# Mixture-of-experts block on one Trainium2 core: the past batch's result added two pairs earlier, and the next routing weights made in fewer VectorE steps

## The chip, the cores and the metric

One core of a Trainium2 chip runs the whole program, all of it in float32. The metric is the device time of one execution in microseconds (us), as the median of the runs. Engines are named as in the profile: PE is TensorE (matmuls; PEld is its loading of weights), DVE is VectorE, ACT is ScalarE, POOL is GpSimd, SP is SyncE, whose queue starts the transfers.

## The reference

The input is 8 batches of 512 tokens of 128 values. A first half (layer norm, modulation, a short recurrent scan and a gate) makes x1. The second half is what matters here:

```python
h = layernorm(x1) * (1 + cb) + sb
scores = softmax(h @ classifier.T)                 # 40 experts: 32 real, 8 "zero"
idx = top_k(scores + correction_bias, 6)
w_full = scatter(scores[idx] * 2.5)                # 512 x 40, zero where not chosen
zero_w = w_full[:, 32:].sum(axis=-1)               # one weight for the 8 zero experts
out = h * zero_w
for e in range(32):
    out += w_full[:, e] * ((silu(h @ Wg[e].T) * (h @ Wu[e].T)) @ Wd[e].T)
result = x1 + gb * out
```

## The kernel before

The first 110 us or so make x1 for all batches and split the expert weights into a high and a low part, so that a float32 product becomes three matmuls (helper `split_product`, L1281 to L1283). Then the batches go one after the other through `experts(c, ...)`, a function that each engine has in a version of its own. It loops over 16 pairs of experts; two experts of inner width 64 fill the 128 rows. The order of work within a pair is written out by hand for each engine, and the engines meet only in semaphores.

For each pair p of batch c, TensorE does the gate product, the up product (3 matmuls of 128x512 each) and the down product of a pair 5 earlier (3 more, `down_product`). The gate product waits until the silu of pair p-2 is done, the up product until `weigh` of pair p-4 is done, since they reuse PSUM banks. ScalarE takes the silu (L654) and the high part of the weighed activation (L647, act_hi). VectorE multiplies silu and up product (`take_up`, L1001) and, two pairs later, multiplies by the routing weights (`weigh`, L1009). GpSimd subtracts to get the low part (L496, act_lo), right behind the high part.

Between these pairs lies other work, put at fixed pairs:

- The past batch's result. At pair 5 VectorE takes the finished sum of the down products out of PSUM (`leave_down`, L988); at pair 8 TensorE transposes it (L1300) into PSUM bank 7, `PREP_B`; `finish` (L994) adds x1 and writes `out_sb`, and its semaphore `out_ready` lets SP start the output transfer. Before the change `finish` stands ahead of pair 10's `take_up`.
- The next batch's routing weights, on VectorE. Softmax pieces at pairs 4 and 7 (L923 to L937), the eight largest at pair 7 (`prepare_top`, L944), marking of the six chosen at pair 8 (`prepare_mark`, L950 to L954), then `prepare_chosen` (L959, behind pair 8's `take_up`), `prepare_weights` at pair 9 (L964, L966) and `prepare_zero` behind pair 9's `take_up` (L971). `scaled` is score times 2.5, made in two parts, L942 and L952.
- At pair 11 TensorE turns the weights around (L1277, eight short matmuls into bank 7). It waits for `weight_done` (from L971) and for `out_ready` (from L994), because it overwrites the bank that `finish` reads. ScalarE copies the result out (L642), SP writes it to DRAM (`kept_w`) and reads it back spread over the partitions (`spread_weights`), one transfer pair for each group of four pairs, and once for the zero experts' row.

VectorE's steps within the routing chain hand over to each other by a counting semaphore: `mark` raises it and `after(n)` waits for n * PRE plus the steps marked so far, so PRE is the number of marked steps a batch.

Of the kernel before, what the change touches and what calls it, by code (L numbers as in the profile page):

```python
# [28 lines left out]
ALU = mybir.AluOpType  # L29
ACT = mybir.ActivationFunctionType  # L30
AX = mybir.AxisListType.X

P = 128
EPS = 1e-5
TOP_K = 6
ROUTE_SCALE = 2.5
# [3 lines left out]
def adaln_block(nc, x, ln_gamma, ln_beta, A, C, w_delta, b_delta, w_in, b_in, w_gate, b_gate,  # L40
# [3 lines left out]
    NT = T // P  # L44
# [3 lines left out]
    E_T = classifier.shape[0]  # L48
    E_R = down.shape[0]
# [7 lines left out]
    with ExitStack() as ctx:  # L57
        def sb(name, shape, dt=F32):
            return ctx.enter_context(nc.sbuf_tensor(name, shape, dt))
# [102 lines left out]
        GROUP = 4  # L162
# [21 lines left out]
        esum = sb("esum", [P, NT])  # L184
        erec = sb("erec", [P, NT])
        score = sb("score", [P, NT, E_T])
        scaled = sb("scaled", [P, NT, E_T])
        biased = sb("biased", [P, NT, E_T + 2])
        marked = sb("marked", [P, NT, E_T + 2])
        top8 = sb("top8", [P, NT, 8])  # L190
        chosen = sb("chosen", [P, NT, E_T])
        weight = sb("weight", [P, NT, E_T])
        zero_w = sb("zero_w", [P, NT])
        act_hi = sb("act_hi", [P, 4, 512], F32R)
        act_lo = sb("act_lo", [P, 4, 512], F32R)

# [148 lines left out]
        @block.sync  # L345
        def _(sp):
            sp.dma_start(wmod_sb[:, :], wmod).then_inc(in_wmod, 16)
            for k in range(4):
                sp.dma_start(x_all[:, 2 * k:2 * k + 2, :, :].rearrange("p b j d -> p (b j) d"),
                             x[2 * k:2 * k + 2].rearrange("b (j p) d -> p (b j) d", p=P)).then_inc(in_x if k else in_x0, 16)  # L350
            sp.dma_start(gb_col[:, 0:1], ln_gamma.unsqueeze(1)).then_inc(in_affine, 16)
            sp.dma_start(gb_col[:, 1:2], ln_beta.unsqueeze(1)).then_inc(in_affine, 16)
            sp.wait_ge(w_pad_done, 1)
            sp.dma_start(w_pad[:, W_PAD:W_PAD + S], w_delta).then_inc(in_w, 16)
            sp.dma_start(w_pad[:, W_PAD + S:W_PAD + 2 * S], w_in).then_inc(in_w, 16)
            sp.dma_start(small[:, 0:S], A).then_inc(in_small, 16)
            sp.dma_start(small[:, S:S + P], C).then_inc(in_small, 16)
            sp.dma_start(small[:, S + P:S + P + 1], b_delta.unsqueeze(1)).then_inc(in_small, 16)
            sp.dma_start(small[:, S + P + 1:S + P + 2], b_in.unsqueeze(1)).then_inc(in_small, 16)
            sp.dma_start(wg_sb[:, :], w_gate).then_inc(in_late, 16)  # L360
            sp.dma_start(bg3[:, :], b_gate.unsqueeze(0).broadcast_to([3, P])).then_inc(in_late, 16)
            sp.dma_start(cls_sb[:, :], classifier).then_inc(in_late, 16)
            sp.dma_start(route_bias_sb[:, :], route_bias.unsqueeze(0).broadcast_to([P, E_T])).then_inc(in_late, 16)
            for e2 in range(2):
                for gu in range(2):
                    sp.dma_start(gu_raw[e2 * INNER:(e2 + 1) * INNER, gu, :, :], gu_view[e2, gu]).then_inc(in_gu, 16)
            sp.dma_start(dn_raw[:, :, :], down.rearrange("e h i -> h e i")).then_inc(in_dn, 16)

            def leave(c):

                sp.wait_ge(out_ready, c + 1)
                sp.dma_start(out_tiles[bass.ds(c, 1)].rearrange("a p j d -> p (a j) d"), out_sb[:, :, :]).then_inc(out_dma, 16)

            def spread_weights(n, par):

                sp.wait_ge(weight_t_done, n + 1)
                sp.dma_start(kept_w[par], weight_t).then_inc(weight_kept, 16)
                sp.wait_ge(weight_kept, (n + 1) * 16)
                for g in range(PAIRS // GROUP):
                    wait(sp, act_done, (n - 1) * PAIRS + GROUP * (g + 1))  # L380
                    for e2 in range(2):
                        one = kept_w[par, GROUP * 2 * g:GROUP * 2 * (g + 1), :].rearrange("(k e2) n -> e2 k n", e2=2)[e2]
                        sp.dma_start(route_w[g][e2 * INNER:(e2 + 1) * INNER, :, :],
                                     one.unsqueeze(0).broadcast_to([INNER, GROUP, 512])).then_inc(in_route[g], 16)
                    if g == 0:
                        wait(sp, zero_done, n)
                        sp.dma_start(zero_rep, kept_w[par, E_R:E_R + 1, :].broadcast_to([P, 512])).then_inc(in_zero, 16)

            spread_weights(0, 0)
            spread_weights(1, 1)  # L390
            for i in range(0, (B - 2) // 2):
                leave(i * 2)
                spread_weights(i * 2 + 2, 0)
                leave(i * 2 + 1)
                spread_weights(i * 2 + 3, 1)
            leave(B - 2)
            leave(B - 1)
            sp.wait_ge(out_dma, 16 * B)
# [284 lines left out]
        def _(dve):  # L683
            v = nc.vector
# [193 lines left out]
                dve.wait_ge(more_v, 1)  # L878


            PRE = 11
            at = [0]

            def mark(ins):

                at[0] += 1
                ins.then_inc(pre_chain, 1)

            def after(n):

                dve.wait_ge(pre_chain, n * PRE + at[0])

# [46 lines left out]

            def prepare_top(n):  # L940
                after(n)
                v.tensor_scalar_mul(scaled[:, :, 0:E_R], score[:, :, 0:E_R], ROUTE_SCALE)  # L942
                for j in range(NT):
                    last = v.max(top8[:, j, :], biased[:, j, 0:E_T])  # L944
                mark(last)

            def prepare_mark(n):

                after(n)
                mark(v.memset(top8[:, :, TOP_K:8], LOW))  # L950
                after(n)
                v.tensor_scalar_mul(scaled[:, :, E_R:E_T], score[:, :, E_R:E_T], ROUTE_SCALE)  # L952
                for j in range(NT):
                    last = v.match_replace(marked[:, j, :], top8[:, j, :], biased[:, j, :], GONE)  # L954
                mark(last)
# [5 lines left out]
            def prepare_weights(n):  # L961
                after(n)
                wait(dve, weight_mm, n)
                mark(v.tensor_tensor(weight[:, :, :], chosen[:, :, :], scaled[:, :, :], ALU.mult))  # L964
                after(n)
                mark(v.tensor_reduce(zero_w[:, :], weight[:, :, E_R:E_T], AX, ALU.add))  # L966


            def prepare_zero(n):
                after(n)  # L970
                v.tensor_copy(weight[:, :, E_R], zero_w[:, :]).then_inc(weight_done, 1)  # L971
                assert at[0] == PRE, at[0]

            def zero_experts(c, par):
# [36 lines left out]
            def experts(c, par, has_prev, has_next, has_two):  # L1011
                for p in range(PAIRS):
                    q = c * PAIRS + p
                    if has_prev and p == LAG:
                        leave_down(c - 1, 1 - par)
                    if not has_prev and p == LEAD:
                        take_up(q, p)
                    if p >= LEAD:
                        weigh(q - LEAD, p - LEAD, c)
                    elif has_prev:  # L1020
                        weigh(q - LEAD, PAIRS + p - LEAD, c - 1)
                    if p == 4:
                        zero_experts(c, par)
                    if has_next and p == 7:
                        prepare_sum(c + 1)
                        prepare_scores(c + 1)
                    if has_next and p == 8:
                        prepare_mark(c + 1)
                    if has_next and p == 9:
                        prepare_weights(c + 1)  # L1030
                    if has_prev and p == 10:
                        finish(c - 1)
                    if has_two and p == 11:
                        prepare_stats(c + 2)
                    if has_prev or p != LEAD:
                        take_up(q, p)
                    if has_next and p == 4:
                        at[0] = 0
                        prepare_shift(c + 1)
                    if has_two and p == 6:  # L1040
                        prepare_v(c + 2)
                    if has_next and p == 7:
                        prepare_top(c + 1)
                    if has_next and p == 8:
                        prepare_chosen(c + 1)
                    if has_next and p == 9:
                        prepare_zero(c + 1)
                    if has_two and p == 11:
                        prepare_moments(c + 2)

# [19 lines left out]
            prepare_mark(0)  # L1070
            prepare_chosen(0)
            prepare_weights(0)
            prepare_zero(0)
            experts(0, 0, False, True, True)
            for i in range(0, (B - 4) // 2):
                experts(i * 2 + 1, 1, True, True, True)
# [299 lines left out]
```

## Time and profile before

| | |
|---|---|
| Time, median of 3 runs | 444.71 us (442.04 to 447.39) |
| Time of the profiled execution | 441.94 us |
| Span of its trace | 440.2 us |
| PE busy | 389.3 us (88%) |
| DVE busy | 314.5 us (71%) |
| ACT busy | 246.5 us (56%) |
| POOL busy | 244.1 us (55%) |
| Mean granted clock of PE | 0.953 |

The span runs from the first to the last instruction in the trace; the execution's own time is longer by 1.7 us. Busy shares are means over a start-up, eight batches and an end, so a single batch has to be read for itself. Matmuls overlap in the trace: a 128x512 matmul has a length of about 0.40 us, while the next one starts 0.23 us behind it.

### The profile page before, as it was taken

The numbers are of one execution on the slowest core, as the hardware profiler recorded it, in microseconds if no ns is written. First come the engines' busy times: TensorE is split into PE (matmuls) and PEld (weight loads), VectorE is DVE, ScalarE is ACT, GpSimd is POOL, SyncE is SP. The second block draws the span as 40 slices with busy tenths as digits, with TensorE's granted clock in tenths as the row PEclk, the third lists the DMA queues.
The fourth block names the chain that finished last, engine by engine and source line by source line (L and its number), as shares of the span: only waits on it lengthen the run. The fifth ranks groups of instructions, "written<-read, shape, count | busy, mean of one in ns | idle before, by whom it ended". The sixth has DMA issues, their size and how long they took to land.

```text
span 440.2 us, 6265 instructions
## 1 busy us (share of the span) xinstructions
PE 389.3 (88%) x1817; PEld 298.4 (68%) x1817; DVE 314.5 (71%) x791; ACT 246.5 (56%) x464; POOL 244.1 (55%) x271
## 2 busy tenths in 40 slices
PE   8385469999739999989989998998999899989995
PEld 6332158765438788768868786886878687768883
DVE  5997956526436966986697779569867956876663
ACT  4797125434526486465746656764756476555552
POOL 5687960004035575575567656655755666466562
PEclk9779859999958999999999999999999899999999
DMA  8890000000099099049407912970792199049500
GB/s 229 142 157 1 0 0 1 0 1 0 8 223 182 8 200 206 1 117 221 101 26 172 210 31 73 211 154 7 170 210 53 31 212 194 1 110 219 109 24 25
DMA packets 33738, 44.47 MB, mean 101 GB/s; under 512 B 2397, under 2 KB 15904, under 8 KB 33704
## 3 DMA queue, kind: packets, MB, share of 16 engines
q1 hardware_dynamic: 33688, 44.07, 47.8%
q8 instruction: 15, 0.25, 0.3%
q14 instruction: 19, 0.16, 0.1%
q10 hardware_dynamic: 16, 0.00, 0.0%
HBM read 41.43 MB, written 2.64 MB: 100 GB/s over the span
## 4 chain that ended last, share of the span: by engine, by line
PE 54%; DVE 21%; ACT 9%; issue 8%; DMA 4%; POOL 2%; SPq 1%; POOLq 0%; DVEq 0%; ACTq 0%
PE bank L1281 14%; PE bank L1283 13%; PE bank L1282 13%; DVE gu_raw L1009 5%; PE bank L1181 2%; DVE bank L1001 2%; PE bank L1202 2%; ACT h_all L539 2%; ACT xn_all L547 2%; PE bank L1277 2%; PE bank L1218 2%; DMA x_all<-in_L_attn_x_dram 2%; ACT L654 2%; DMA x_all<-kept_w 2%; PE bank L1265 1%
## 5 line engine op out<-in xcount | busy, mean ns | idle before, releaser
L496 POOL TENSOR_TENSOR act_lo<-gu_raw,act_hi 128x512 fp32r<-128x512 f32 x127 | 164.9, 1303 | 129.2 <-ACT act_hi L647 128.9
L1001 DVE TENSOR_TENSOR bank<-gu_raw,bank 128x512 f32<-128x512 f32 x128 | 88.4, 691 | 73.2 <-ACT gu_raw L654 38.3
L647 ACT ACTIVATE act_hi<-gu_raw 128x512 fp32r<-128x512 f32 x128 | 80.5, 629 | 74.6 <-DVE gu_raw L1009 73.2
L1281 PE MATMUL bank<-h_hi,w_hi 128*128 128x512 f32 x256 | 106.1, 414 | 8.4 <-DVE gu_raw L1009 8.3
L654 ACT ACTIVATE gu_raw<-bank 128x512 f32<-128x512 f32 x128 | 75.4, 590 | 56.6 <-PE bank L1283 56.5
L1282 PE MATMUL bank<-h_lo,w_hi 128*128 128x512 f32 x256 | 102.5, 401 | 0.0
L1283 PE MATMUL bank<-h_hi,w_lo 128*128 128x512 f32 x256 | 102.5, 400 | 0.0
L1281 PEld LDWEIGHTS bank<-h_hi,w_hi 128*128 128x128 f32 x256 | 49.1, 192 | 22.2 <-DVE gu_raw L1009 9.2
L1283 PEld LDWEIGHTS bank<-h_hi,w_lo 128*128 128x128 f32 x256 | 48.8, 191 | 11.8
L1282 PEld LDWEIGHTS bank<-h_lo,w_hi 128*128 128x128 f32 x256 | 49.1, 192 | 9.9
L1281 PE MATMUL bank<-act_hi,w_hi 128*128 128x512 f32 x128 | 52.1, 407 | 0.7 <-POOL act_lo L496 0.6
L1283 PE MATMUL bank<-act_hi,w_lo 128*128 128x512 f32 x128 | 51.1, 399 | 0.0
L1282 PE MATMUL bank<-act_lo,w_hi 128*128 128x512 f32 x128 | 50.9, 397 | 0.0
L1281 PEld LDWEIGHTS bank<-act_hi,w_hi 128*128 128x128 f32 x128 | 24.3, 190 | 9.8 <-DVE gu_raw L988 2.6
L1009 DVE TENSOR_TENSOR gu_raw<-bank,x_all 128x512 f32<-128x512 f32 x32 | 21.8, 683 | 9.6 <-DMA x_all<-kept_w 9.6
L1283 PEld LDWEIGHTS bank<-act_hi,w_lo 128*128 128x128 f32 x128 | 24.3, 190 | 6.0
L1282 PEld LDWEIGHTS bank<-act_lo,w_hi 128*128 128x128 f32 x128 | 24.3, 190 | 5.5
L590 ACT ACTIVATE H<-bank 128x128 f32<-128x128 f32 x24 | 9.6, 401 | 28.7 <-PE bank L1218 20.4
L479 POOL TENSOR_TENSOR ve<-mv,eps 128x4 f32<-128x4 f32 x8 | 1.6, 201 | 41.9 <-DVE mv L911 41.9
L1101 PE MATMUL bank<-zero_bf 128*128 128x512 bf16 (+1 forms) x71 | 21.8, 401 | 1.0 <-DVE zero_bf L694 1.0
L839 DVE TENSOR_TENSOR h_in<-H,scan_in 128x128 f32<-128x128 f32 x21 | 9.1, 432 | 18.1 <-ACT H L590 18.1
L1009 DVE TENSOR_TENSOR gu_raw<-bank,route_own 128x512 f32<-128x512 f32 x32 | 21.8, 684 | 0.0
(164 smaller groups left out, 588.1 us busy)
## 6 DMA issues: line engine op xcount, KB each, us to landing
x_all<-kept_w SPq DMA_DIRECT2D x16, 512.0 KB, 6.0
rows_room<-kept_w SPq DMA_DIRECT2D x16, 512.0 KB, 10.5
scan_in<-kept_w SPq DMA_DIRECT2D x16, 512.0 KB, 14.1
route_own<-kept_w SPq DMA_DIRECT2D x16, 512.0 KB, 14.1
x_all<-in_L_attn_x_dram SPq DMA_DIRECT2D x4, 512.0 KB, 6.6
gu_raw<-_L_ffn_gate_up_proj_dram SPq DMA_DIRECT2D x4, 512.0 KB, 9.4
rows_room<-kept_w SPq DMA_DIRECT2D x8, 256.0 KB, 7.2
out_dram<-dn_raw SPq DMA_DIRECT2D x8, 256.0 KB, 2.3
```

Source lines behind the costliest of these rows:

```text
L496: g.tensor_tensor(act_lo[:, p % 4, :], act4[:, p % 4, :], act_hi[:, p % 4, :].bitcast(F32), ALU.subtract).then_inc(lo_done, 1)
L539: done = a.activation(h_all[:, b, j, :], x_all[:, b, j, :], ACT.Identity, bias=mr[:, 0, par, j:j + 1], scale=rs[:, 0, par, j:j + 1])
L590: a.activation(H[:, k::SEG_LEN], bank[:, SCAN[n % 2], 0:COLS], ACT.Tanh).then_inc(step_h, 1)
L647: a.activation(act_hi[:, slot, :], act4[:, slot, :], ACT.Identity).then_inc(hi_done, 1)
L654: a.activation(silu_g[:, p % 2, :], bank[:, GATE_B[p % 2], :], ACT.Silu).then_inc(silu_done, 1)
L839: v.tensor_tensor(h_in[:, :], H[:, k::SEG_LEN], delta[:, k + 1::SEG_LEN], ALU.mult).then_inc(step_in, 1)
L1001: v.tensor_tensor(bank[:, UP_B[p % 4], :], silu_g[:, p % 2, :], bank[:, UP_B[p % 4], :], ALU.mult).then_inc(gated_done, 1)
L1009: v.tensor_tensor(act4[:, p % 4, :], bank[:, UP_B[p % 4], :], route_w[p // GROUP][:, p % GROUP, :], ALU.mult).then_inc(act_done, 1)
L1101: mm(to[:, 512 - cols:512], zero_bf[:, :], zero_bf[:, :].unsqueeze(1).broadcast_to([P, cols // P, P]), start=True, stop=True)
L1281: mm(dst, w_hi[:, which, pair, :], hi, start=first, stop=False)
L1282: mm(dst, w_hi[:, which, pair, :], lo, start=False, stop=False)
L1283: return mm(dst, w_lo[:, which, pair, :], hi, start=False, stop=last)
```

## The change

`finish(c - 1)` moves from pair 10, ahead of that pair's `take_up`, to pair 8, behind that pair's `take_up` and ahead of `prepare_chosen(c + 1)`. The tensor `scaled` and its two multiplies (L942, L952) go; `prepare_weights` multiplies score by 2.5 and by the choice in one `scalar_tensor_tensor`. The weight tensor has 41 columns: column 0 takes the zero experts' sum directly, and columns 1 to 40 the weights. So the copy L971 and `prepare_zero` go, and the sum itself raises `weight_done`. TensorE still turns columns 0 to 32, and the rows read back are shifted by one. PRE falls from 11 to 10.

```diff
-        scaled = sb("scaled", [P, NT, E_T])
-        weight = sb("weight", [P, NT, E_T])
-        zero_w = sb("zero_w", [P, NT])
+        weight = sb("weight", [P, NT, 1 + E_T])
...
-                        one = kept_w[par, GROUP * 2 * g:GROUP * 2 * (g + 1), :].rearrange("(k e2) n -> e2 k n", e2=2)[e2]
+                        one = kept_w[par, 1 + GROUP * 2 * g:1 + GROUP * 2 * (g + 1), :].rearrange("(k e2) n -> e2 k n", e2=2)[e2]
...
-                        sp.dma_start(zero_rep, kept_w[par, E_R:E_R + 1, :].broadcast_to([P, 512])).then_inc(in_zero, 16)
+                        sp.dma_start(zero_rep, kept_w[par, 0:1, :].broadcast_to([P, 512])).then_inc(in_zero, 16)
...
-            PRE = 11
+            PRE = 10
...
             def prepare_top(n):
                 after(n)
-                v.tensor_scalar_mul(scaled[:, :, 0:E_R], score[:, :, 0:E_R], ROUTE_SCALE)
...
                 mark(v.memset(top8[:, :, TOP_K:8], LOW))
                 after(n)
-                v.tensor_scalar_mul(scaled[:, :, E_R:E_T], score[:, :, E_R:E_T], ROUTE_SCALE)
...
             def prepare_weights(n):
                 after(n)
                 wait(dve, weight_mm, n)
-                mark(v.tensor_tensor(weight[:, :, :], chosen[:, :, :], scaled[:, :, :], ALU.mult))
+                mark(v.scalar_tensor_tensor(out=weight[:, :, 1:1 + E_T], in0=score[:, :, :], scalar=ROUTE_SCALE,
+                                            in1=chosen[:, :, :], op0=ALU.mult, op1=ALU.mult))
                 after(n)
-                mark(v.tensor_reduce(zero_w[:, :], weight[:, :, E_R:E_T], AX, ALU.add))
-
-
-            def prepare_zero(n):
-                after(n)
-                v.tensor_copy(weight[:, :, E_R], zero_w[:, :]).then_inc(weight_done, 1)
+                v.tensor_reduce(weight[:, :, 0], weight[:, :, 1 + E_R:1 + E_T], AX, ALU.add).then_inc(weight_done, 1)
...
                     if has_next and p == 9:
                         prepare_weights(c + 1)
-                    if has_prev and p == 10:
-                        finish(c - 1)
...
                     if has_next and p == 7:
                         prepare_top(c + 1)
+                    if has_prev and p == 8:
+                        finish(c - 1)
                     if has_next and p == 8:
                         prepare_chosen(c + 1)
-                    if has_next and p == 9:
-                        prepare_zero(c + 1)
```

## Rows read from the trace of the kernel before

**Rows 1.** Busy time by batch (stretch, length, PE, PEld, DVE, ACT, POOL, clock, DMA).

```profile
188.71:228.16 39.45, 37.70 (x177) 30.24 (x178) 30.48 (x72) 24.01 (x43) 24.76 (x22) 1.00 0.57 122
...
346.52:386.95 40.43, 38.62 (x169) 30.37 (x170) 29.91 (x71) 24.14 (x43) 23.60 (x21) 0.96 0.57 119
```

**Rows 2.** TensorE's waits, whole span (us in total, times, longest).

```profile
PE bank L1277 <- DVE dn_raw L994: 10.5, 6, 1.8
```

**Rows 3.** Timeline of TensorE around L1277, batch 0 and batch 2 (start, length).

```profile
148.85 0.40 PE L1283 MATMUL bank<-act_hi,w_lo 128*128 128x512 f32 x1
149.23 1.06 PE L1277 MATMUL bank<-ident,weight 128*33 128x128 f32 x8
...
226.02 0.40 PE L1283 MATMUL bank<-act_hi,w_lo 128*128 128x512 f32 x1
228.16 1.03 PE L1277 MATMUL bank<-ident,weight 128*33 128x128 f32 x8 [1.74 <-DVE dn_raw L994]
```

**Rows 4.** Timeline of VectorE, pairs 7 to 10 of batch 2.

```profile
219.98 0.72 DVE L942 TENSOR_SCALAR scaled<-score 128x128 f32<-128x128 f32 x1
220.62 0.49 DVE L944 MAX8 top<-biased 128x8 f32<-128x40 f32 x4
221.04 0.67 DVE L1009 TENSOR_TENSOR gu_raw<-bank,rows_room 128x512 f32<-128x512 f32 x1
...
221.76 0.18 DVE L952 TENSOR_SCALAR scaled<-score 128x32 f32<-128x32 f32 x1
221.85 0.09 DVE L954 MATCH_VALUE_LOAD marked<-top,biased 128x8 f32 x1
...
222.54 0.69 DVE L1001 TENSOR_TENSOR bank<-gu_raw,bank 128x512 f32<-128x512 f32 x1
223.13 0.91 DVE L959 TENSOR_TENSOR chosen<-marked,biased 128x160 f32<-128x160 f32 x1
223.97 0.68 DVE L1009 TENSOR_TENSOR gu_raw<-bank,rows_room 128x512 f32<-128x512 f32 x1
224.57 0.31 DVE L964 TENSOR_TENSOR weight<-chosen,scaled 128x160 f32<-128x160 f32 x1
224.91 0.19 DVE L966 TENSOR_REDUCE zero_w<-weight 128x4 f32<-128x32 f32 x1
...
225.61 1.21 DVE L971 COPY weight<-zero_w 128x4 f32<-128x4 f32 x1
...
227.34 0.68 DVE L994 TENSOR_TENSOR dn_raw<-bank,h_all 128x512 f32<-128x512 f32 x1
```

**Rows 5.** Timeline of GpSimd over the same stretch.

```profile
219.18 1.44 POOL L496 TENSOR_TENSOR act_lo<-gu_raw,act_hi 128x512 fp32r<-128x512 f32 x1 [0.82 <-ACT act_hi L647]
220.57 1.30 POOL L474 TENSOR_TENSOR h_all<-dn_raw,h_all 128x512 f32<-128x512 f32 x1
222.57 1.29 POOL L496 TENSOR_TENSOR act_lo<-gu_raw,act_hi 128x512 fp32r<-128x512 f32 x1 [0.69 <-ACT act_hi L647]
225.52 1.28 POOL L496 TENSOR_TENSOR act_lo<-gu_raw,act_hi 128x512 fp32r<-128x512 f32 x1 [1.65 <-ACT act_hi L647]
```

**Rows 6.** VectorE's groups by shape (busy us, mean ns of one, idle before).

```profile
L988 DVE SCALAR_TENSOR_TENSOR gu_raw<-bank,now_gb,dn_raw 128x512 f32<-128x512 f32 x8 | 5.9, 742 | 1.1 <-PE bank L1283 1.1
```

**Rows 7.** Timeline of TensorE: transposes of pair 8, first up matmul of pair 11.

```profile
219.53 0.60 PE L1300 MATMUL bank<-ident,gu_raw 128*128 128x128 f32 x4
...
224.86 0.39 PE L1281 MATMUL bank<-h_hi,w_hi 128*128 128x512 f32 x1
```

**Rows 8.** Timeline ahead of the first batch's weights.

```profile
113.55 0.17 DVE L971 COPY weight<-zero_w 128x4 f32<-128x4 f32 x1
...
116.28 1.06 PE L1277 MATMUL bank<-ident,weight 128*33 128x128 f32 x8
```

**Rows 9.** Busy time and granted clock of two stretches, columns as in rows 1.

```profile
348.00:349.00 1.00, 1.00 (x4) 0.72 (x4) 1.00 (x5) 0.96 (x3) 0.56 (x1) 0.50 0.26 78
392.00:424.00 32.00, 32.00 (x141) 25.86 (x140) 21.55 (x35) 17.05 (x31) 19.38 (x15) 1.00 0.71 148
```

More of the change, by code:

```diff
@@ L1072, in _ @@
             prepare_weights(0)
-            prepare_zero(0)
             experts(0, 0, False, True, True)
```

## The prediction, made before the change was run

> **What bounds the kernel now.** I read four views in this order.
>
> First the busy times by batch. In a steady batch TensorE is busy 37.70 of 39.45 us, VectorE 30.48, ScalarE 24.01 and GpSimd 24.76 [rows 1]. So TensorE sets the pace, and 1.75 us a batch is all that can come back without taking matmuls away.
>
> Second, TensorE's waits. The largest is at L1277, the product that transposes the next batch's weights: 10.5 us in 6 waits, all put down to VectorE's L994, which is `finish` [rows 2]. 10.5 / 6 = 1.75: this one wait is the whole hole in each batch. It stands at pair 11 of batches 1 to 6 (the second one is shown), between the last matmul of down_product, started at 226.02, and L1277 at 228.16 [rows 3]. Neighbouring 128x512 matmuls start 0.233 us apart, so without the wait L1277 would start at 226.02 + 0.23 = 226.25: 1.91 us a batch are lost, 0.17 more than the 1.74 of the row, which counts from a modelled end. L1277 waits for two things: weight_done (the copy L971) and out_ready (L994, which reads the PSUM bank that L1277 overwrites).
>
> Third, VectorE's own order in that stretch [rows 4]. The copy of four elements takes 1.21 us, from 225.61 to 226.82; then come weigh(8) (L1009, the weighing of pair 8, which the program does two pairs later) and `finish` at 227.34, done at 228.02. The 128-column L942 takes 0.72.
>
> Fourth, GpSimd beside it [rows 5]. Its operations end at 220.62, 221.87, 223.86 and 226.80. L942 ends at 220.70, L959 at 224.04 and the copy at 226.82: each ends just behind a GpSimd operation that was under way when it started. The same copy takes 0.17 us ahead of the first batch, where nothing of GpSimd runs beside it [rows 8]. So the copy is 0.17 us of work and about 1.0 us of waiting for GpSimd's 1.28 us subtraction.
>
> **The change, part by part** (times of the batch shown).
>
> *L942 goes.* VectorE then starts the max step at 219.98 in place of 220.62 and reaches weigh(6) at 220.40 in place of 221.04: 0.64 us earlier [rows 4]. The max reads one tensor in SBUF. The bound from below is that it waits for GpSimd as L942 did, and then nothing is saved here. I take 0.64. The Trainium skill (SBUF — State Buffer, Who interferes with whom) says that a VectorE instruction with at most one SBUF input, outside the two-port modes, does not contend with GpSimd, and that the loser of a contention blocks fully. L942's row agrees with the second half. By the first the saving is the whole 0.64, and weigh(7) gains a reserve; with a saving of 0 it has none, and rival A below would deserve some 0.2.
>
> *L952 goes*: 0.09 from its start to the next step's [rows 4]. The mark steps then run from about 221.11 to 221.80, and take_up(8) starts at 221.80 in place of 222.54.
>
> *`finish` moves to behind take_up(8).* Its price is one 128x512 step, 0.60 us from start to start (as between take_up(8) at 222.54 and L959 at 223.13). It waits for TensorE's transposes L1300 of pair 8, which end at 220.13 [rows 7]; VectorE comes to it at 222.39, so 2.26 us of cover. It also waits for the past output DMA, a whole batch old. Behind it stand L959 and weigh(7). SP's queue waits for out_ready ahead of the output DMA and then the next weights; that moves 4.4 us earlier (228.02 to 223.07) and delays nothing.
>
> *L959 (`chosen`)* would start at 222.99. GpSimd's act_lo(6) follows weigh(6) by 1.53 us (221.04 to 222.57 [rows 4, 5]), so it comes at 221.93 and ends at 223.21; `chosen` ends some 0.18 behind it, at 223.4. weigh(7) then starts at 223.3 in place of 223.97 and ends at 224.0. If the max step saves nothing, act_lo(6) stays at 222.57, `chosen` ends at 224.04 as before, and weigh(7) stays at 223.97. This matters: the up product of pair 11 starts its first matmul at 224.86 [rows 7] and needs weigh(7), done today at 223.97 + 0.6 = 224.6: hardly 0.2 us to spare.
>
> *The multiply becomes one instruction of two scalars.* No row shows this form on 128x160 SBUF operands. L964 takes 0.31; with a scalar in front the 128x512 form takes 742 ns [rows 6] against 0.69 for the plain product at 222.54, so +0.05: I take 0.36. Upper bound: it starts beside a GpSimd operation and waits it out, +1.28. GpSimd's act_lo(7) begins 1.55 behind weigh(7), thus at 224.9, and the multiply runs from 223.9 to 224.3, so I expect no collision.
>
> *The sum writes column 0 and releases TensorE itself; the copy goes.* Its time is that of L966, 0.19. weight_done falls at 224.5 in place of 226.82. TensorE wants it at about 226.0, when it would load the weights: 1.5 us of cover, more than the 1.28 bound. VectorE then does take_up(9), and weigh(8) ends near 225.9 in place of 227.4. TensorE needs that for the up product of pair 12, at 226.25 + 1.0 + 0.7 = 227.9: 2 us of cover.
>
> **The sum.** Both releases of L1277 come before 226.02, so TensorE never stops there. The six waits of 10.5 us are worth 10.5 + 6 x 0.17 = 11.5 from start to start. Batch 0 has no `finish`: L1277 starts at 149.23, 0.38 behind its predecessor's start where 0.23 would do [rows 3], and the copy was its last release: 0.15. In the start-up the copy ends at 113.72 and L1277 comes at 116.28 for reasons of its own [rows 8]: nothing. One more term: the batch from 346.52 to 386.95 took 40.43, 0.98 over its neighbours, and its granted clock is 0.96 [rows 1]. The clock stood at 0.50, its lower level of 1.2 GHz, soon after the wait that ends at 346.52, and at 1.00 in a stretch where TensorE is fed without a stop [rows 9]. With the wait gone this goes too: 0.98. Total 11.5 + 0.15 + 0.98 = 12.6. The rest of the batch keeps its relative times, as VectorE waits for TensorE in it and moves along.
>
> The profiled execution took 441.94 us (span 440.2 and 1.7 around it): 441.94 - 12.6 = 429.3. The median of the runs, 444.71, is 2.8 above it. If those 2.8 stay, the median becomes 432.1; if they are more such falls of the clock behind the six waits, 429.3. I predict the middle, **430.7 us**. A measurement of this kernel can tell about 1% from no change.
>
> **The rivals.**
>
> *A, the moved step makes weigh(7) late.* If `chosen` starts just behind the start of act_lo(6), it waits all of it: 222.99 + 1.28 + 0.19 = 224.46, weigh(7) ends at 225.07, and the up product of pair 11, whose weight load is due some 0.23 ahead of 224.86, stops for about 0.45. Six batches: 2.7 us, 433.4 from 430.7. For it speaks the thin margin of today; against it that act_lo(6) is tied to weigh(6) and comes 1 us too early.
>
> *B, the weights stay late.* If the sum into column 0 were held as the copy was, weight_done would stay at 226.8, L1277 would start near 227.0 and keep 0.75 of its 1.91. Six batches: 4.5 us, and a clock fall may stay: 435.2 to 436.2. Against it: L966 ran beside no GpSimd operation and will again.
>
> *C, slower: the clock.* Without its six pauses TensorE is fed for 300 us on end. If the granted clock then fell to its lower level now and then, as at 348 us [rows 9], each 128x512 matmul would take up to twice its 0.23, some 0.2 more (an estimate, from the half clock). 12.6 us of gain are eaten by 63 such matmuls, about 27 us at that level; with 60 us of it the time is 444.7 - 12.6 + 28 = 460. Against it: the stretch from 392 to 424 us is fully fed at 1.00 [rows 9].
>
> *D, nothing*: the wait is replaced by one for another thing at the same place, 444.7. The covers worked out above (2.3, 1.5 and 2 us) speak against it.
>
> **How the numbers follow.** Forecast 0.83; A 0.08; B 0.04; C 0.03; D 0.02. Range: the lowest and highest run shown less 12.6 are 429.4 and 434.8; below that, 2 us for a run without any clock loss after start-up; above, A added to the median that keeps its 2.8, 434.8, with a little over: **427.5 to 435.5**. Faster by over 1%: 0.95 (forecast, A, B); within 1%: 0.02; slower by over 1%: 0.03.
>
> **What the profile after would show.** The wait of L1277 gone from TensorE's list, and batches of about 37.55 us. `finish` behind the take_up of pair 8, with no idle time ahead of it. `chosen` still stretched by GpSimd, but ending before 223.5 of this batch's scale; the multiply near 0.36, the sum near 0.19, no copy. Granted clock 1.00 in all the batches behind the first. Wrong would be: a wait at the up product of pair 11 (A), one at L1277's successor on the sum (B), granted clock below 1.00 inside the batches (C).

## The result, and the profile after

The changed kernel takes 429.11 us (median of 10 runs, 428.42 to 430.06), the kernel before 444.70 in the same session (440.59 to 447.39). The ratio is 0.967, with a 95% interval of 0.964 to 0.971. That is 15.6 us less, and the spread of the runs shrinks from 6.8 to 1.6 us. Ratios, here and below, leave out runs over 1.5% above the fastest of the same kernel, while medians and ranges hold all runs. The profiled execution took 428.26 us, its span is 426.5.

The list of TensorE's waits over the whole span (total, times, longest) begins:

```profile
PE bank L1153 <- ACT xn_all L545: 9.7, 6, 3.6
PE bank L1270 <- DVE gu_raw L1001: 8.3, 1, 8.3
```

The first line of [rows 2], the wait for `finish`, is gone without a successor; the weights' product, now L1266, is nowhere in the list. The 8.3 us are the wait for the very first routing weights, in batch 0. The busy times by batch (columns as in [rows 1]) answer to [rows 1]:

```profile
148.14:185.82 37.68, 37.68 (x177) 30.29 (x178) 27.78 (x69) 23.85 (x43) 24.45 (x22) 1.00 0.64 128
185.82:223.50 37.68, 37.68 (x178) 30.28 (x178) 28.15 (x69) 24.14 (x43) 24.75 (x22) 1.00 0.60 128
...
336.52:373.29 36.77, 36.77 (x170) 29.32 (x170) 27.26 (x67) 23.80 (x42) 23.46 (x21) 1.00 0.62 131
```

TensorE is busy 37.68 of 37.68 us: there is no hole left in a steady batch. VectorE has 2.3 us less to do. The last of the three is shorter because no product for a second next batch stands in it.

VectorE's timeline of pairs 7 to 10 of batch 2 answers to [rows 4]:

```profile
217.04 0.50 DVE L941 MAX8 top<-biased 128x8 f32<-128x40 f32 x4
217.46 0.68 DVE L1001 TENSOR_TENSOR gu_raw<-bank,rows_room 128x512 f32<-128x512 f32 x1
...
218.89 0.69 DVE L993 TENSOR_TENSOR bank<-gu_raw,bank 128x512 f32<-128x512 f32 x1
219.48 0.69 DVE L986 TENSOR_TENSOR dn_raw<-bank,h_all 128x512 f32<-128x512 f32 x1
220.08 0.40 DVE L955 TENSOR_TENSOR chosen<-marked,biased 128x160 f32<-128x160 f32 x1
220.40 0.68 DVE L1001 TENSOR_TENSOR gu_raw<-bank,rows_room 128x512 f32<-128x512 f32 x1
221.00 0.31 DVE L960 SCALAR_TENSOR_TENSOR weight<-score,chosen 128x160 f32<-128x160 f32 x1
221.34 0.19 DVE L963 TENSOR_REDUCE weight<-weight 128x4 f32<-128x32 f32 x1
```

GpSimd beside it, and TensorE's transposes of pair 8, the last matmul of the down product and the weights' product, answer to [rows 5], [rows 7] and [rows 3]:

```profile
216.24 1.44 POOL L494 TENSOR_TENSOR act_lo<-gu_raw,act_hi 128x512 fp32r<-128x512 f32 x1 [0.83 <-ACT act_hi L645]
217.63 1.29 POOL L472 TENSOR_TENSOR h_all<-dn_raw,h_all 128x512 f32<-128x512 f32 x1
219.00 1.29 POOL L494 TENSOR_TENSOR act_lo<-gu_raw,act_hi 128x512 fp32r<-128x512 f32 x1
221.95 1.30 POOL L494 TENSOR_TENSOR act_lo<-gu_raw,act_hi 128x512 fp32r<-128x512 f32 x1 [1.65 <-ACT act_hi L645]
```

```profile
216.60 0.60 PE L1289 MATMUL bank<-ident,gu_raw 128*128 128x128 f32 x4
...
223.10 0.40 PE L1272 MATMUL bank<-act_hi,w_lo 128*128 128x512 f32 x1
223.43 1.06 PE L1266 MATMUL bank<-ident,weight 128*33 128x128 f32 x8
```

The transposes start at 216.60 here and at 219.53 before [rows 7], so 2.93 puts the two batches on one scale. On the scale of before, `chosen` starts at 223.01 (forecast 222.99) and ends at 223.41 (223.4), weigh(7) starts at 223.33 (223.3), the sum ends at 224.46 (224.5), and the weights' product starts at 226.36 (226.25). The max step takes 0.50 us (217.04 to 217.54), as before (0.49), though GpSimd's subtraction of 216.24 to 217.68 now covers it from start to end.

### The profile page after: what moved, and what is told of

The parts are those of the page before. It is cut to its first block, busy times and chain, and to the rows that moved or that the text cites. A ratio compares the mean times of both kernels' runs of the same rounds, so it can differ in the third digit from the quotient of the medians.

```text
span 426.5 us, 6241 instructions
## 1 busy us (share of the span) xinstructions
PE 386.2 (91%) x1817; PEld 296.4 (69%) x1817; DVE 298.7 (70%) x767; ACT 247.2 (58%) x464; POOL 244.1 (57%) x271
## 4 chain that ended last, share of the span: by engine, by line
PE 79%; ACT 6%; DVE 6%; DMA 4%; POOL 2%; issue 2%; SPq 1%; POOLq 0%; DVEq 0%; ACTq 0%
PE bank L1270 22%; PE bank L1272 21%; PE bank L1271 21%; PE bank L1170 3%; PE bank L1191 2%; ACT h_all L537 2%; ACT xn_all L545 2%; PE bank L1266 2%; DMA x_all<-in_L_attn_x_dram 2%; PE bank L1207 2%; DMA x_all<-kept_w 2%; PE bank L1254 2%; PE bank L1165 2%; DVE xn_all L799 1%; PE bank L1185 1%
## 5 line engine op out<-in xcount | busy, mean ns | idle before, releaser
L993 DVE TENSOR_TENSOR bank<-gu_raw,bank 128x512 f32<-128x512 f32 x128 | 88.5, 692 | 75.5 <-PE bank L1272 38.4
L1001 DVE TENSOR_TENSOR gu_raw<-bank,rows_room 128x512 f32<-128x512 f32 x32 | 21.7, 679 | 0.0
```

Of the source, the lines that this page charges most:

```text
L993: v.tensor_tensor(bank[:, UP_B[p % 4], :], silu_g[:, p % 2, :], bank[:, UP_B[p % 4], :], ALU.mult).then_inc(gated_done, 1)
L1001: v.tensor_tensor(act4[:, p % 4, :], bank[:, UP_B[p % 4], :], route_w[p // GROUP][:, p % GROUP, :], ALU.mult).then_inc(act_done, 1)
```

## The experiments

All are compared with the kernel before on the same chip: 443.1 us (7 runs) for the first four, 445.1 us (11 runs) for the last four.

**The move alone.** The kernel before with

```diff
-                    if has_prev and p == 10:
-                        finish(c - 1)
...
+                    if has_prev and p == 8:
+                        finish(c - 1)
                     if has_next and p == 8:
                         prepare_chosen(c + 1)
```

> The kernel before with finish moved to pair 8 alone; the two scaled multiplies and the copy stay. My theory: out_ready comes early, but the copy still ends near 226.8 on the scale of batch 2 before, so the weights' product starts near 227.0 in place of 228.16: batches of about 38.35 us in place of 39.45, 6.6 us in all plus what clock falls go with it, 433 to 438 us. Rival, the move carries the whole gain: batches of 37.7 and 429 to 430 us.

Measured: 432.6 us (432.3 to 433.6), ratio 0.980 (0.974 to 0.986). Its VectorE and TensorE around the weights' product of batch 2:

```profile
223.63 0.69 DVE L1001 TENSOR_TENSOR bank<-gu_raw,bank 128x512 f32<-128x512 f32 x1
224.23 1.21 DVE L971 COPY weight<-zero_w 128x4 f32<-128x4 f32 x1
```

```profile
187.29 1.06 PE L1277 MATMUL bank<-ident,weight 128*33 128x128 f32 x8 [0.45 <-DVE weight L971]
225.49 1.06 PE L1277 MATMUL bank<-ident,weight 128*33 128x128 f32 x8 [0.46 <-DVE weight L971]
```

The batches are 38.20 us long (225.49 - 187.29; forecast 38.35). The wait has changed its owner: from `finish` to the copy, which still takes 1.21 us, and 0.46 us of it stays. The move alone doesn't carry the whole gain. The time lies just below the range expected (433 to 438), probably because the clock gave back more than I had counted (below).

**The shorter chain alone.** The changed kernel with `finish` put back:

```diff
-                    if has_prev and p == 8:
-                        finish(c - 1)
...
                         prepare_weights(c + 1)
+                    if has_prev and p == 10:
+                        finish(c - 1)
```

> The changed kernel with finish put back ahead of pair 10's take_up; one multiply, sum in column 0, no copy. My theory: VectorE saves 1.75 us ahead of finish, which ends near 226.25, and the weights' product starts 0.14 behind it, at 226.4: just where it starts in the changed kernel, so 37.7 to 37.8 us a batch and 429 to 431 us. Rival, the move is needed: at least half of the wait stays, batches over 38.5, over 434 us.

Measured: 429.4 us (429.1 to 429.6), ratio 0.973 (0.967 to 0.978). TensorE's weights' products of batches 2, 5 and 6:

```profile
224.03 1.03 PE L1266 MATMUL bank<-ident,weight 128*33 128x128 f32 x8
...
337.02 1.05 PE L1266 MATMUL bank<-ident,weight 128*33 128x128 f32 x8
374.13 1.03 PE L1266 MATMUL bank<-ident,weight 128*33 128x128 f32 x8 [0.29 <-DVE dn_raw L986]
```

Batches of 37.67 us, as in the changed kernel. Only batch 6, which has less work on TensorE ahead of that place, shows a rest of 0.29 us. So the shorter chain would have done nearly everything without the move; together they overshoot, as the hole has only one size.

**The copy as a sum over one element.** The kernel before with

```diff
-                v.tensor_copy(weight[:, :, E_R], zero_w[:, :]).then_inc(weight_done, 1)
+                v.tensor_reduce(weight[:, :, E_R], zero_w[:, :].unsqueeze(2), AX, ALU.add).then_inc(weight_done, 1)
```

> The kernel before with the copy of four elements made by a tensor_reduce over one element each; same place, same data, same waits. Theory that the copy stands for GpSimd's operation: the instruction takes under 0.25 us in place of 1.21, finish ends 1.0 us earlier, batches of about 38.4 us, 434 to 439 us. Rival, the 1.2 us come from the place or the semaphores and not from the kind of instruction: it takes 1.2 us again and the time stays at 442 to 447.

Measured: 433.0 us (432.2 to 434.3), ratio 0.981 (0.976 to 0.987). VectorE's group of this line (busy us, mean ns of one), in this kernel and, in the second fence, in the kernel with the move alone, where it is still a copy:

```profile
L971 DVE TENSOR_REDUCE weight<-zero_w 128x4 f32<-128x4 f32 x8 | 1.2, 156 | 0.0
```

```profile
L971 DVE COPY weight<-zero_w 128x4 f32<-128x4 f32 x8 | 8.7, 1082 | 0.0
```

In this kernel's batch 2 the sum starts inside GpSimd's subtraction, where the copy stood:

```profile
222.67 1.29 POOL L496 TENSOR_TENSOR act_lo<-gu_raw,act_hi 128x512 fp32r<-128x512 f32 x1 [1.65 <-ACT act_hi L647]
222.77 0.16 DVE L971 TENSOR_REDUCE weight<-zero_w 128x4 f32<-128x4 f32 x1
```

Same data, same place and same waits as the copy of 1.21 us in [rows 4], and 0.16 us. (The mean of 1082 ns has the short copy ahead of batch 0 in it.) The second explanation (place or semaphores) is out. Batches are 38.37 us long (forecast 38.4). This edit of one instruction alone brings 10 us by the medians (8 by the ratio), where the whole change brings 15.6 (14.5 by its ratio). The Trainium skill (SBUF — State Buffer, Who interferes with whom) states just this difference, that a copy can use the pair of ports shared with GpSimd and a reduction on trn2 cannot; the two rows agree.

**The two scaled multiplies left out, copy and `finish` kept.** The kernel before with

```diff
-                v.tensor_scalar_mul(scaled[:, :, 0:E_R], score[:, :, 0:E_R], ROUTE_SCALE)
...
-                v.tensor_scalar_mul(scaled[:, :, E_R:E_T], score[:, :, E_R:E_T], ROUTE_SCALE)
...
-                mark(v.tensor_tensor(weight[:, :, :], chosen[:, :, :], scaled[:, :, :], ALU.mult))
+                mark(v.scalar_tensor_tensor(out=weight[:, :, :], in0=score[:, :, :], scalar=ROUTE_SCALE,
+                                            in1=chosen[:, :, :], op0=ALU.mult, op1=ALU.mult))
```

> The kernel before without the two scaled multiplies (score times 2.5 times the choice in one instruction); copy and finish stay. Theory: weigh(7) comes 0.64 us earlier, the copy is still held by GpSimd's next subtraction, which also comes 0.64 earlier, so finish gains 0.65: batches of 38.8 us, 437 to 441 us. Rival, the max step takes over the wait of the large multiply: nothing moves, 39.45 us a batch.

Measured: 436.0 us (435.2 to 437.1), ratio 0.987 (0.981 to 0.993). The copy and GpSimd's subtraction beside it:

```profile
224.26 1.23 DVE L970 COPY weight<-zero_w 128x4 f32<-128x4 f32 x1
```

```profile
224.17 1.30 POOL L496 TENSOR_TENSOR act_lo<-gu_raw,act_hi 128x512 fp32r<-128x512 f32 x1 [1.65 <-ACT act_hi L647]
```

Both moved together, the copy is held as long as ever (it ends at 225.49, the subtraction at 225.47), and the batches are 38.82 us (forecast 38.8). The max step didn't take over the wait. The time is 1 us below the range expected here and in the kernel before this one, and a little less below it with the move alone. In the traces of the three kernels the granted clock is 1.00 throughout batches 1 to 6, so the falls of the clock seem to go when the pause gets shorter; one trace and four runs of each don't prove it.

**The wait filled.** The kernel before with zeros multiplied on TensorE where it stands:

```diff
+                    if has_prev and has_next and p == 11:
+                        pe.wait_ge(silu_done, q)
+                        keep_warm(bank[:, GATE_B[(p + 1) % 2], :], 7)
                     if has_next and p == 11:
                         prepare_weights(c + 1)
```

> The kernel before with seven matmuls of zeros put on TensorE into the gap ahead of the weights' product of batches 1 to 6 (into the bank of the next gate product, behind the silu that frees it). Nothing else moves, so the batches keep their 39.45 us. Theory that the pauses bring the falls of the clock: no fall behind them, the runs spread by under 2 us, at the changed kernel's 429.1 + 6 x 1.77 = 439.7 us, 439 to 441. Rival, the falls come whatever TensorE does there: median 443 to 445 and a spread of 6 us or more, as before.

Measured: 439.8 us (439.1 to 440.4), ratio 0.989 (0.983 to 0.995), where before has 445.1 (440.6 to 447.1). The weights' products stand 39.46 us apart, and the last is the one that was 40.43 before [rows 1]:

```profile
227.04 1.03 PE L1277 MATMUL bank<-ident,weight 128*33 128x128 f32 x8 [0.22 <-DVE dn_raw L994]
266.49 1.03 PE L1277 MATMUL bank<-ident,weight 128*33 128x128 f32 x8 [0.21 <-DVE dn_raw L994]
...
345.41 1.03 PE L1277 MATMUL bank<-ident,weight 128*33 128x128 f32 x8 [0.21 <-DVE dn_raw L994]
384.29 1.03 PE L1277 MATMUL bank<-ident,weight 128*33 128x128 f32 x8 [0.27 <-DVE dn_raw L994]
```

The last of these stretches, with its granted clock (columns as in [rows 1]):

```profile
345.41:384.29 38.88, 38.60 (x176) 29.82 (x177) 29.94 (x71) 24.02 (x43) 23.55 (x21) 1.00 0.60 124
```

Nothing but useless work was added, and the steady batches are as long as before. Yet the kernel is 5.3 us faster by the medians (4.8 by the ratio, whose interval lies wholly below 1), and its spread is 1.3 us in place of 6.5. The 11 runs of the kernel before bear it out: their mean granted clock is 0.942 in those of 447 us, 0.953 in those of 442, and 0.955 and 0.959 in the two below 441. So the pauses brought the falls of the clock, more in one run and fewer in another.

**The first load's wait filled.** The changed kernel with

```diff
                     gate_product(c, par, p)
+                    if not has_prev and p == 4:
+                        keep_warm(bank[:, DOWN_B, :], 36)
                     wait(pe, act_done, q - 3)
```

> The changed kernel with 36 matmuls of zeros in batch 0, while TensorE waits 8.3 us for the first routing weights. Theory: the clock stays at its upper level from 127 to 137 us, where it is 0.65 on average now, and batch 0 gets 3 to 5 us shorter: 424 to 426.5 us. Rival, the zeros don't hold the clock or hold up the up product behind them: 429 us or more.

Measured: 427.1 us (426.7 to 427.8), ratio 0.961 (0.955 to 0.967): better than both kernels, by 2.0 us against the changed one (428.4 to 430.1), and less than expected. First the changed kernel, then this one, busy times and granted clock in 2 us stretches behind the load (columns as in [rows 1]):

```profile
130.00:132.00 2.00, 2.00 (x8) 1.81 (x8) 1.88 (x5) 0.63 (x1) 2.00 (x2) 0.50 1.08 208
```

```profile
130.00:132.00 2.00, 2.00 (x10) 1.64 (x9) 1.97 (x4) 0.92 (x2) 2.00 (x2) 1.00 1.07 210
```

```profile
137.18 0.50 PE L1270 MATMUL bank<-h_hi,w_hi 128*128 128x512 f32 x1 [0.81 <-ACT gu_raw L652]
```

```profile
133.59 1.28 ACT L635 ACT_TABLE_LOAD   x1
134.88 0.34 ACT L635 ACTIVATE ex<-ls 128x160 f32<-128x160 f32 x1
135.24 1.28 ACT L652 ACT_TABLE_LOAD   x1
136.53 0.60 ACT L652 ACTIVATE gu_raw<-bank 128x512 f32<-128x512 f32 x1
```

The clock is held, as expected. But TensorE now runs ahead and then stands for the other engines, here 0.81 us for ScalarE's silu at 136.53, which comes behind the exponential of the next batch's softmax and two table loads of 1.28 us around it. From the first weights' product (pair 2 of batch 0) to the second one (its pair 11) it takes 30.99 us in place of 32.05: 1.1 us less. Where the other 0.9 us of the 2.0 between the medians come from isn't shown. That part of my theory, that the time at half clock was all on the path, fell.

**One more step of 0.6 us ahead of `finish`, and two more.** The changed kernel with the following edit, and with `range(2 ...)` in the second one; the last `finish` of the program is left as it is:

```diff
             def finish(c, extra=True):
...
+                for r in range(1 if extra else 0):
+                    v.tensor_tensor(spare[:, r, :], bank[:, PREP_B, :],
+                                    h_all[:, c, :, :].rearrange("p j d -> p (j d)"), ALU.add)
```

> The changed kernel with one more step of 0.6 us, a sum into a spare tensor, ahead of finish. It tests how much room weigh(7) has at the up product of pair 11. Theory: weigh(7) is in reserve by 0.6 us, so nothing stops: 429 to 429.7 us, batches of 37.7. Rival, the reserve is smaller, or GpSimd's subtraction is met: 431 us and over.

> The changed kernel with two more steps of 0.6 us ahead of finish. Theory: now weigh(7) is late for the up product of pair 11 by 0.5 to 0.6 us in six batches: batches of 38.2 us, 432 to 433 us, and the wait of TensorE stands at that up product and not at the weights' product. Rival, VectorE has room to spare: 429 to 430.

Measured: 429.1 us (428.2 to 430.1) with one, 432.0 us (431.8 to 432.9) with two. With one, the batches are 37.68 us, as in the changed kernel. With two, they are 38.08 us, and TensorE's timeline of pair 11 has a gap after the gate product, just where VectorE's weigh(7) (first line) ends, while the weights' product follows without one:

```profile
223.81 0.68 DVE L1005 TENSOR_TENSOR gu_raw<-bank,rows_room 128x512 f32<-128x512 f32 x1
224.01 0.40 PE L1276 MATMUL bank<-h_hi,w_lo 128*128 128x512 f32 x1
224.55 0.50 PE L1274 MATMUL bank<-h_hi,w_hi 128*128 128x512 f32 x1
...
225.81 0.40 PE L1276 MATMUL bank<-act_hi,w_lo 128*128 128x512 f32 x1
226.14 1.06 PE L1270 MATMUL bank<-ident,weight 128*33 128x128 f32 x8
```

The two matmuls at the gap start 0.54 us apart in place of 0.23, and the batch is 0.40 us longer (expected 0.5 to 0.6). So weigh(7) had over 0.6 us of room at the up product of pair 11 and under 1.2, and from there a late weigh(7) stops TensorE just where rival A put it.

## Why the prediction was right, and where it was off

The time fell in the range and on the side that was forecast. Point by point:

- *The wait of L1277 is the whole hole in a steady batch, and both its releases come early enough.* Shown: 39.45 us became 37.68, the wait is gone, and no other took its place.
- *The order of events on VectorE.* Shown to 0.04 us, with the interaction with GpSimd: weigh(6) comes earlier, so does act_lo(6), and `chosen` is held for 0.1 us only where it was held for 0.6.
- *The copy's 1.21 us are a wait for GpSimd.* It was argued from ends that coincide; the copy written as a sum shows it, and so does the copy that moved together with its subtraction.
- *Sizes of single steps.* The multiply with a constant in front takes 0.31 us and not 0.36. The nearest row [rows 6] reads its scalar from memory; the plain multiply would have been the better neighbour.
- *The worth of a wait* was put at 1.91 us and measured 1.78 in five of the six batches (39.45 against 37.67 or 37.68). The weights' product starts 0.33 us behind its predecessor even without a wait, and not 0.23. In the last of the six it was worth 2.11: the batch with the wait filled takes 38.88 us and the changed kernel's 36.77, as there is less work on TensorE ahead of that place. Together that makes 11.0 us, not 11.5. In batch 0 the same 0.33 leaves 0.05 of the 0.15.
- *The clock term was mis-sized*, by far the largest error. In the profiled trace it was worth 1.55 us, not 0.98: I compared the batch that ends at 386.95 with its neighbours, but with the wait filled and a clock of 1.00 it takes only 38.88 us in place of 40.43. Over the runs it is worth 5.3 us (445.1 against 439.8 with the wait filled). At 1.55 us for one fall that would be three to four falls in a median run, an estimate, as the kernel before has a single trace. The prediction carried 0.98 and half of the 2.8 us by which the median stood above the profiled run, 2.4 in all.

11.0 us for the waits and 5.3 for the clock make 16.3, against 15.6 measured in another set of runs. The first term of the forecast was 0.5 too large and the second 2.9 too small, so that 430.7 came within 1.6 us is in part luck. In the two traces alone 12.6 of the 13.7 us between the spans lie in batches 1 to 6: 5 x 1.78 + 2.11 + 1.55. The other 1.2 lie ahead of batch 0's weights' product at pair 11 (149.23 against 148.07) and aren't attributed to the change: in the traces of the kernels here, leaving aside the one with zeros in batch 0, it starts between 147.5 and 150.0, with and without the change.

Rivals: A's place is real, but it is reached only with two more steps of 0.6 us, and in the changed kernel `chosen` (220.08) doesn't meet the start of act_lo(6) (219.00). B (the sum held as the copy was) is out: L963 takes 0.19. C (the fully fed clock falls) is out: 1.00 in all six batches of the trace, and runs that spread by 1.6 us; it is the pauses that cost the clock. D is out.

What stays open: why one pause of 1.75 us is followed by a fall and the next, equal one is not. The kernels with a wait of 0.46 us left (the move alone), 0.67 (the copy as a sum) and 1.10 (no scaled multiplies) spread by 1.4, 2.1 and 1.9 us and show no fall in their traces, but four runs of each are too few to say that a shorter pause never brings one.

## What to carry to other kernels

When the binding engine has one hole per iteration, list everything that releases it; here the shorter chain alone filled nearly all of it (429.4 us) and the move alone most of it (432.6), and their sum could not exceed it. Price a pause of TensorE with what the clock loses behind it, and read that price from many runs, not from one trace: a wide spread of equal runs is a hint by itself. Before shortening a chain on VectorE, look for tiny instructions with long durations that end together with one of GpSimd.

## What the runs showed of the hardware

A copy of 128x4 values takes 1.21 us on VectorE when it starts inside a 1.28 us subtraction of GpSimd, and the same values moved by a one-element reduction take 0.16. The six pauses cost 11.0 us by themselves and 5.3 us more by the clock (445.1 against 439.8); 7 matmuls of zeros in each remove the second part. A scalar_tensor_tensor with a constant in front takes as long as the plain product on 128x160, 0.31 us. Holding the clock through the 8.3 us load wait brought 2.0 us, though the granted clock in the stretch behind it doubled from 0.50 to 1.00.
